# Dispatched rows as two f16 halves, with both experts and both gates in every row

### Which function is being tuned?

```python
x = x + tanh(g_xattn) * attention(ctx, ctx, layernorm(x))      # heads of 64 tokens, 16 batches
z = layernorm(x)
probs = softmax(z @ gate_w.T)
topk_probs, topk_idx = top_k(probs, 2)
h = gelu(z @ w1[:, e, :].T + b1[e])          # for both e of topk_idx
y = h @ w2[:, e, :].T + b2[e]
x = x + tanh(g_ffn) * sum_k(y * topk_probs)
```

### What does the change do?

A row is halved once, before it is sent: ScalarE writes the normalised row to `x2n`, makes its f16 high half and VectorE its low half, and both halves lie in the 128 words of the row. Behind them stand one result number per token, both gates and both experts' numbers (133 words instead of 130), so that one row serves both sends. The halves of groups 0 to 2 are made before the sends. The receiver transposes the loaded halves as they are; `split_rows` is gone. `gates_of` compares the tile's expert with the two in each row and makes the gate and the result number of every slot, once for tiles 0 to 7 and once for tiles 8 to 22.

```diff
-ROW = P + 2
-TARGET, GATE = P, P + 1
+TARGET, GATE, CHOSEN = P, P + 1, P + 3
+ROW, ROW_HOME = CHOSEN + TOP_K, CHOSEN + EXPERTS + 1
...
-    HIGH: [26.2, 30.8, 30.85, 34.5],
-    LOW: [27.25, 34.3],
+    HIGH: [18.25, 25.25, 29.45, 34.45],
+    LOW: [20.15, 27.25, 32.45],
...
         def send(pool, g, t):
             pool.wait_ge(row_ok, g + 1)
-            pool.wait_ge(rows_ok, t + 1)
+            pool.wait_ge(low_ok, g + 1)
             for k in range(TOP_K):
                 pool.indirect_dma_start(rows_dram, bass.IndirectOffsetOnAxis(ap=slot[:, t, k:k + 1], axis=0),
-                                        rows[:, t, k, :], None).then_inc(sent, 16)
+                                        rows[:, t, 0:ROW], None).then_inc(sent, 16)
...
-                    act.activation(row_f[:, t, :, 0:P], x1[:, t, None, :].to_broadcast((P, TOP_K, P)), ACT.Identity,
+                    act.activation(x2n[:, t, :], x1[:, t, :], ACT.Identity,
                                    bias=nbias[:, t:t + 1], scale=rstd2[:, t:t + 1]).then_inc(rows_ok, 1)
...
             def first_gated(t):
-                act.wait_ge(loaded[t], 16)
+                act.wait_ge(gates_ok, 1)
...
             def turn_rows(t):
-                pe.wait_ge(parts_ok, t - EARLY + 1)
+                pe.wait_ge(loaded[t], 16)
                 to = xs_ps[t % 2][:, :].bitcast(F16)
                 for c in range(2):
-                    mm = pe.transpose(to[:, c * P:(c + 1) * P], parts[:, t % XS, c, :], ident16[:])
+                    mm = pe.transpose(to[:, c * P:(c + 1) * P], in_16[:, t, c, :], ident16[:])
...
                     one_hots(0, 0, STARTS[2])
                     pads()
-                    rows_low(2)
                     one_hots(0, STARTS[2], STARTS[3])
                     rows_low(3)
...
-            def split_rows(t):
-                v.wait_ge(loaded[t], 16)
...
+            def gates_of(a, b, expert):
+                for t in range(a, b):
+                    v.wait_ge(loaded[t], 16)
+                n = then(v.tensor_tensor(mine[:, a:b, :], in_rows[:, a:b, CHOSEN:CHOSEN + TOP_K], expert[:, :, None].to_broadcast((P, b - a, TOP_K)),
+                                         ALU.is_equal))
+                v.wait_ge(dve, n)
+                then(v.tensor_tensor(slot_target[:, a:b], in_rows[:, a:b, TARGET], mine[:, a:b, 1], ALU.add))
+                n = then(v.tensor_tensor(my_gates[:, a:b, :], mine[:, a:b, :], in_f[:, a:b, GATE:GATE + TOP_K], ALU.mult))
+                v.wait_ge(dve, n)
+                v.tensor_reduce(slot_gate[:, a:b], my_gates[:, a:b, :], AX_X, ALU.add).then_inc(gates_ok, 1)
...
             for t in range(EARLY, N_TILES + 1):
                 if t + LAG < N_TILES:
                     copy_rows(t + LAG)
-                if t + LAG + 1 < N_TILES:
-                    split_rows(t + LAG + 1)
                 if t + 2 in (6, 7):
                     low_weights(t + 2)
+                if t == EARLY:
+                    gates_of(0, EXPERTS, tile_no[:, 0:EXPERTS, 0])
+                if t == EXPERTS:
+                    gates_of(EXPERTS, N_TILES, tile_e[:])
                 if t - 1 >= EARLY:
                     gated(t - 1)
```

More of the change, by code:

```diff
@@ L129, in gated_block @@
         region_row = sb("region_row", [P, max(SIZES), EXPERTS], BF16)
-        target = sb("target", [P, TILES, TOP_K], I32)
+        target = sb("target", [P, TILES], I32)
         pad_rows = sb("pad_rows", [P, ROW], I32)
@@ L195, in gated_block @@
         sorted_l = sb("sorted_l", [P, TILES, EXPERTS], F32)
-        index = sb("index", [P, TILES, EXPERTS], U32)
         choice = sb("choice", [P, TILES, TOP_K, EXPERTS], F32)
@@ L204, in gated_block @@
         slot = sb("slot", [P, TILES, TOP_K], U32)
-        rows = sb("rows", [P, TILES, TOP_K, ROW], I32)
+        x2n = sb("x2n", [P, TILES, P], F32)
+        rows = sb("rows", [P, TILES, ROW_HOME], I32)
         counts = sb("counts", [P, EXPERTS], F32)
@@ L225, in gated_block @@
         hot = sb("hot", [P, EARLY, TILES, SLOT_TILE], F16)
-        rows_16 = sb("rows_16", [P, TILES, 2, P], F16)
         xs_first = sb("xs_first", [P, EARLY, 2, SLOT_TILE], F16)
         in_rows = sb("in_rows", [P, N_TILES, ROW], I32)
-        parts = sb("parts", [P, XS, 2, P], F16)
+        mine = sb("mine", [P, N_TILES, TOP_K], F32)
+        my_gates = sb("my_gates", [P, N_TILES, TOP_K], F32)
+        slot_gate = sb("slot_gate", [P, N_TILES], F32)
+        slot_target = sb("slot_target", [P, N_TILES], U32)
         xs_t = sb("xs_t", [P, XS, 2, SLOT_TILE], F16)
@@ L238, in gated_block, with halves_of @@
         row_f, in_f = rows[:].bitcast(F32), in_rows[:].bitcast(F32)
+        index = rows[:].bitcast(U32)[:, :, CHOSEN:CHOSEN + EXPERTS]
+        def halves_of(words):
+            return words[:].bitcast(F16)[:, :, 0:2 * P].rearrange("p t (c d) -> p t c d", c=2)
+        row_16, in_16 = halves_of(rows), halves_of(in_rows)
         res = sb("res", [P, TILES, TOP_K, P], F32)
@@ L289, in gated_block @@
         loaded = [sem(f"loaded{t}") for t in range(N_TILES)]
-        parts_ok, xs_in_ps, xs_ok, hid_in_ps, hid_ok = sem("parts_ok"), sem("xs_in_ps"), sem("xs_ok"), sem("hid_in_ps"), sem("hid_ok")
+        gates_ok, xs_in_ps, xs_ok, hid_in_ps, hid_ok = sem("gates_ok"), sem("xs_in_ps"), sem("xs_ok"), sem("hid_in_ps"), sem("hid_ok")
         y_in_ps, y_ok = sem("y_in_ps"), sem("y_ok")
@@ L385, in _ @@
             pool.iota(region_i[:], [[REGION, EXPERTS]], base=FIRST_ROW, channel_multiplier=0).then_inc(iotas, 1)
-            pool.iota(target[:], [[TOP_K * P, TILES], [1, TOP_K]], base=0, channel_multiplier=TOP_K).then_inc(iotas, 1)
+            pool.iota(target[:], [[TOP_K * P, TILES]], base=0, channel_multiplier=TOP_K).then_inc(iotas, 1)
             pool.iota(tile_i[:], [[1, FURTHER], [0, EXPERTS]], base=0, channel_multiplier=0).then_inc(iotas, 1)
@@ L425, in _ @@
             pool.tensor_copy(slot_no[:], slot_i[:]).then_inc(numbers_set, 1)
-            pool.tensor_copy(rows[:, :, :, TARGET], target[:]).then_inc(numbers_set, 1)
+            pool.tensor_copy(rows[:, :, TARGET], target[:]).then_inc(numbers_set, 1)
             for i in range(len(PIECES)):
@@ L456, in _ @@
                     pool.wait_ge(y_ok, t - EARLY + 1)
-                pool.indirect_dma_start(results_dram, bass.IndirectOffsetOnAxis(ap=in_rows[:].bitcast(U32)[:, t, TARGET:TARGET + 1], axis=0),
+                pool.indirect_dma_start(results_dram, bass.IndirectOffsetOnAxis(ap=slot_target[:, t:t + 1], axis=0),
                                         y_sb[:, t, :], None, bounds_check=limit,
@@ L544, in rows_high @@
                 act.wait_ge(rows_ok, STARTS[g + 1])
-                act.activation(rows_16[:, group(g), 0, :], row_f[:, group(g), 0, 0:P], ACT.Copy).then_inc(high_ok, 1)
+                act.activation(row_16[:, group(g), 0, :], x2n[:, group(g), :], ACT.Copy).then_inc(high_ok, 1)
             def bias_high():
@@ L562, in first_gated @@
             def first_gated(t):
-                act.wait_ge(loaded[t], 16)
+                act.wait_ge(gates_ok, 1)
                 act.wait_ge(first_out_ok, t + 1)
-                act.activation(y_sb[:, t, :], y_sb[:, t, :], ACT.Copy, scale=in_f[:, t, GATE:GATE + 1]).then_inc(gated_ok, 1)
+                act.activation(y_sb[:, t, :], y_sb[:, t, :], ACT.Copy, scale=slot_gate[:, t:t + 1]).then_inc(gated_ok, 1)
             for step, g in ORDER:
@@ L754, in gather @@
                     for c in range(2):
-                        mm = pe.matmul(gather_ps[e % 2][:, c * P:(c + 1) * P], rows_16[:, t, c, :], hot[:, e, t, :],
+                        mm = pe.matmul(gather_ps[e % 2][:, c * P:(c + 1) * P], row_16[:, t, c, :], hot[:, e, t, :],
                                        start=t == 0 and c == 0, stop=t == TILES - 1 and c == 1)
@@ L949, in rows_low @@
                 v.wait_ge(high_ok, g + 1)
-                v.tensor_tensor(rows_16[:, group(g), 1, :], row_f[:, group(g), 0, 0:P], rows_16[:, group(g), 0, :], ALU.subtract).then_inc(low_ok, 1)
+                v.tensor_tensor(row_16[:, group(g), 1, :], x2n[:, group(g), :], row_16[:, group(g), 0, :], ALU.subtract).then_inc(low_ok, 1)
             def score_max(g):
@@ L1023, in gates @@
                 v.wait_ge(dve, n)
-                then(v.scalar_tensor_tensor(row_f[:, group(g), :, GATE], exps[:, group(g), 0:TOP_K], tanhs[:, 1:2],
+                then(v.scalar_tensor_tensor(row_f[:, group(g), GATE:GATE + TOP_K], exps[:, group(g), 0:TOP_K], tanhs[:, 1:2],
                                             exp_rec[:, group(g), None].to_broadcast((P, SIZES[g], TOP_K)), ALU.mult, ALU.mult))
@@ L1130, in table_rows @@
                 v.tensor_scalar(tile_rows[:], tile_base[:], float(SLOT_TILE), float(PAD_ROW), ALU.mult, ALU.min).then_inc(table_ok, 1)
-            def split_rows(t):
-                v.wait_ge(loaded[t], 16)
-                if t >= EARLY + XS:
-                    v.wait_ge(xs_in_ps, t - EARLY - XS + 1)
```

(15 more changed lines are left out.)

### What does the profiler show before the change?

One profiled execution on the slowest core, in us unless ns is written; L12 is line 12 of the kernel. 1 busy time (PEld: TensorE's weight loads), 2 busy tenths in 40 slices (PEclk: granted clock), 3 DMA queues, 4 the chain that ended last, 5 costly groups with the idle time before them and its releaser, 6 DMA issues.

```text
span 91.6 us, 2708 instructions
## 1 busy us (share of the span) xinstructions
PE 75.9 (83%) x812; PEld 66.7 (73%) x812; DVE 65.3 (71%) x307; ACT 57.1 (62%) x174; POOL 51.1 (56%) x82
## 2 busy tenths in 40 slices
PE   4987798865796457999999999999999999999400
PEld 1374476454772455999979999999999999999300
DVE  2179738998999899999987758479885664617360
ACT  4265689974878697569777867765775676440000
POOL 6975498007778777780000387787778756105150
PEclk9999999999555555579999999999999999999998
DMA  1999999791012112541465345511111110078043
GB/s 21 297 388 394 436 443 429 226 304 33 29 58 65 58 58 87 174 124 33 94 139 114 70 118 118 149 57 56 39 32 49 37 47 20 28 219 228 18 125 104
DMA packets 11662, 12.65 MB, mean 138 GB/s; under 512 B 1379, under 2 KB 10615, under 8 KB 11392
## 3 DMA queue, kind: packets, MB, share of 16 engines
q1 hardware_dynamic: 9840, 9.74, 33.5%
q0 software_dynamic: 1120, 2.12, 7.1%
q10 hardware_dynamic: 688, 0.61, 2.4%
HBM read 8.18 MB, written 4.48 MB: 138 GB/s over the span
## 4 chain that ended last, share of the span: by engine, by line
PE 43%; DVE 29%; DMA 15%; issue 4%; SPq 3%; ACT 1%; POOL 1%; POOLq 1%; DVEq 0%
PE bank L828 17%; DMA res<-results 6%; DMA ctx_sb<-in_ctx_t 6%; DVE hot L945 6%; PE bank L810 4%; PE bank L812 4%; PE bank L811 4%; PE bank L654 3%; DMA results<-y_sb,in_rows 2%; PE bank L794 2%; PE bank L703 2%; DVE x L969 2%; DVE w_lo L1071 2%; PE bank L672 2%; DVE stats L976 2%
## 5 line engine op out<-in xcount | busy, mean ns | idle before, releaser
L610 ACT ACTIVATE hid<-bank,wp 128x128 f32<-128x128 f32 x92 | 26.4, 367 | 13.2 <-PE bank L812 13.1
L457 POOL DMA_INDIRECT results<-y_sb,in_rows x19 | 19.2, 1013 | 16.7 <-ACT y_sb L566 10.4
L828 PE MATMUL bank<-w_sb,hid 128*128 (+1 forms) x184 | 25.8, 284 | 0.0
L828 PEld LDWEIGHTS bank<-w_sb,hid 128*128 128x128 f32 x184 | 22.7, 194 | 0.0
L373 POOL DMA_INDIRECT dispatched<-rows,slot x16 | 16.0, 998 | 9.4 <-DVE slot L1038 5.2
L810 PE MATMUL bank<-xs_t,w_hi 128*128 128x128 f16 x76 | 13.7, 219 | 0.0
L811 PE MATMUL bank<-xs_t,w_hi 128*128 128x128 f16 x76 | 13.7, 219 | 0.0
L812 PE MATMUL bank<-xs_t,w_lo 128*128 128x128 f16 x76 | 13.7, 219 | 0.0
L1145 DVE COPY xs_t<-bank 128x256 f16<-128x256 f16 x19 | 5.5, 291 | 8.8 <-PE bank L794 8.7
L810 PEld LDWEIGHTS bank<-xs_t,w_hi 128*128 (+1 forms) x76 | 7.4, 98 | 0.1
L811 PEld LDWEIGHTS bank<-xs_t,w_hi 128*128 (+1 forms) x76 | 7.4, 98 | 0.0
(11 more groups left out here) (174 smaller groups left out, 170.4 us busy)
## 6 DMA issues: line engine op xcount, KB each, us to landing
w_sb<-in_w SPq DMA_DIRECT2D x2, 2048.0 KB, 11.5
in_rows<-dispatched SPq DMA_DIRECT2D x23, 65.0 KB, 2.1
results<-zeros SPq DMA_DIRECT2D x1, 1024.0 KB, 5.2
res<-results SPq DMA_DIRECT2D x4, 256.0 KB, 4.5
dispatched<-pad_rows SPq DMA_DIRECT2D x9, 65.0 KB, 2.9
ctx_sb<-in_ctx_t SPq DMA_DIRECT2D x1, 512.0 KB, 5.5
wp<-in_wpack ACTq DMA_DIRECT2D x1, 342.0 KB, 3.5
results<-y_sb,in_rows POOLq DMA_INDIRECT x19
```

Source lines behind the costliest of these rows:

```text
L457: pool.indirect_dma_start(results_dram, bass.IndirectOffsetOnAxis(ap=in_rows[:].bitcast(U32)[:, t, TARGET:TARGET + 1], axis=0), y_sb[:, t, ...
L610: mm = act.activation(hid[:, t % HIDS, b, :], hid_ps[h % len(hid_ps)][:, (b % HALVES) * P:(b % HALVES + 1) * P], ACT.Gelu_apprx_tanh, bias ...
L828: mm = pe.matmul(to, hid[:, t % HIDS, b, :], w2_sb[:, e, b * P:(b + 1) * P], start=False, stop=b == BLOCKS - 1)
```

### What were the times without the change?

| what | value |
|---|---|
| median of 3 runs | 93.12 us (93.11 to 93.93) |
| span of the profiled execution | 91.6 us, 2,708 instructions |
| TensorE busy, whole span | 75.9 us (83%) |
| VectorE busy | 65.3 us (71%) |
| ScalarE busy | 57.1 us (62%) |
| GpSimd busy | 51.1 us (56%) |
| TensorE in 47.0 to 76.7 us | 29.67 us busy, granted clock 1.00 |
| VectorE in 47.0 to 76.7 us | 21.09 us busy |
| granted clock, 24 to 40 us | 0.50 to 0.51 |
| a load of dispatched rows (65 KB), issue to landing | 2.1 us median of 23 |
| `split_rows`: first half, second half | 0.22 and 0.29 us each at 46.3 us |
| TensorE's wait for VectorE's halves, after 36 us | 0.2 us in all |
| gating of one tile on VectorE | 0.345 us mean |

### Faster or slower?

The edit cost 6.1% of the run time.

The changed kernel takes 99.62 us in the median (four executions, 98.09 to 101.06) against 93.16 us before: it is slower, by a ratio of 1.0607 with a 95% interval of 1.0519 to 1.0696. The ratio is taken from the two shorter executions, as disturbed ones are left out. The trace is of the execution of 98.09 us; its span is 96.3 us against 91.6 us before, so it explains 4.7 us, and what the longer executions added is not traced.

A forecast was written before the change was run, and what follows sets the result against it. TensorE was taken as the limit from 47.0 to 76.7 us, busy 29.67 of 29.70 us. 93.1 + 0.3 (low half of group 0) + 1.5 (wait for fifteen loads) = 94.9 us, range 93.7 to 96.3.

The forecast's parts named there:

- The place and the direction: Wait for fifteen loads before tile 7's gating stops TensorE at tile 9's output; slower by over 1% given 0.78.
- the time of the loads: Loads of tiles 8 to 22: last landing near 59.4 us, 59.7 with the shift; TensorE then stands about 1.5 us.
- the front: VectorE's chain before the expert loop: group 0's low half, now ahead of its slots, adds 0.3 us.
- the high side: After TensorE's stall: a falling clock would cost one or two us more; no separate chance given.
- the removed halving buys nothing: Loop over tiles: VectorE's two halving instructions per tile (0.22 and 0.29 us) lie beside TensorE's chain, so removal gains nothing.

### Why the prediction found the wait and missed its size

The main cause of the loss is one wait: VectorE waits for all fifteen loads of tiles 8 to 22 before it makes their gates, inside its loop and ahead of the gating of tile 7, whose own gate is already made and whose PSUM bank the output of tile 9 needs. In the trace of the changed kernel VectorE stands 4.34 us there and TensorE 3.26 us. With the gates made in two calls, the first behind the gating of tile 7 and each when its loads have long landed, and everything else of the change kept, the kernel took 93.12 us against 92.71 us before (ratio 1.0027, 0.998 to 1.0074), where the change as it was took 99.62 us against 93.16. How much of this comes from the split and how much from the new place was not tried.

Point by point:

- **The place and the direction were right.** The forecast was that TensorE, busy 29.67 of 29.70 us in the loop over the tiles, has no slack, and that the one wait for fifteen loads would stop it at the output of tile 9. It did; the only other new wait was 0.38 us on the first loads, ahead of the loop.
- **The step that failed was the time of the loads.** The prediction moved them by its 0.3 us for the front, put the last landing at 59.7 us and sized TensorE's wait at 1.5 us. The fifteen issues ended at 59.98 us (57.60 before), VectorE went on at 61.66 us, and the wait was 3.26 us. All sixteen sends must land before the first load, and GpSimd's sends fell behind at three places: the start came 0.35 us later, the first sends of groups 1 and 2 stood 0.61 and 1.12 us behind their forerunners instead of 0.30, and the last two took 1.54 and 1.74 us instead of 0.96 and 1.25. The first sends of groups 1 and 2 are those that now wait for a group's low half as well; that this is what held them is an inference, and the longer last sends have no cause shown. Neither was tried by itself. There is a small slip in the same sum: the output of tile 9 was taken to begin at 58.93 us, where its second instruction stands; its first began at 58.71, so the forecast wait should have been 0.2 us longer.
- **The two add up to more than each alone.** The late sends without the single wait cost nothing that could be measured (the 1.0027 above, with at most 0.7% by its interval). The single wait put into the kernel before, with its early loads, stopped TensorE for 0.61 us in the trace; its time spread too widely for a verdict. The wait put together with the late loads made 3.26 us.
- **The clock was left out of the sum.** This is the second step that failed: a fall of the clock stood on the high side only, as one or two us, and counted nothing in the 94.9. After the 3.26 us of idle time TensorE started again at 62.70 us, and its granted clock was 0.56 from 64 to 65 us and 0.50, the 1.2 GHz level, from 65 to 67 us. Tiles 9 to 18 took 17.81 us instead of 16.06. With twelve unused matmuls run during the wait the clock stayed at 1.00 and they took 16.14 us, though TensorE was held up longer there (6.40 us from the output of tile 8 to that of tile 9, against 5.21). The Trainium skill, in "TensorE: Matmul & The Clock Gate", section "HAM oscillation — how this bites in real kernels", describes matmul loops in which each wait for data leaves the next stretch of work at half clock. The trace agrees in part: 1.7 us were lost behind one wait of 3.26 us, but here the work began at full clock (1.00 from 63 to 64 us) and the clock fell only after that.
- **The front was roughly right.** A low half ahead of the slots of group 0 was put at 0.3 us. It pushed VectorE's chain by 0.34 us. TensorE was 0.45 us late at the last matmuls that gather rows in SBUF (44.27 us against 43.82), stood 0.38 us on the first late loads where it had stood 0.18 us on the halving, and was 0.60 us late at tile 8. In the trace of the changed kernel the stretch at half clock in the front also begins about 3 us earlier (granted clock 0.87 from 19 to 20 us; before, 0.91 from 22 to 23 us); what that cost was not tried.
- **That the removed halving buys nothing was wrong by half a us.** Before, the gating of the last scattered tile stood behind the copy and the halving of a later tile: its output began at 74.77 us and the gating at 76.75, 1.98 us later. After, it is 80.51 and 82.03, 1.52 us: 0.46 us came off the path to the last scatter. Set against the 0.60 us of the front this would leave about 0.1 us where the wait is gone, an estimate; the kernel with the gates in two calls measured 0.4 us more than the kernel before in the median, and their interval does not tell that from nothing.

The sum of the trace, against the kernel before: 0.60 us of lag at tile 8, 3.39 more at tile 9, 1.75 of clock, 0.46 less at the last gating and 0.6 less in the tail (0.53 of it the load of the results, which varies from trace to trace) make 4.7 us. The prediction of 94.9 us (93.7 to 96.3) missed the traced execution's 98.09 us by the wait's size and the clock, 1.8 and 1.7 us; the smaller terms together took 0.3 us back. The other executions took up to 101.06 us; what they added stays open, with a mean granted clock from 0.848 to 0.894 over their spans against 0.868.

### What carries over to other kernels?

When work for many tiles is batched into one instruction, the batch waits for the last input and is due at its first use; place it by the landing of the last load, split it so that no part waits for what its first use does not need, and let nothing that is ready stand behind it in the same engine's program. When a change makes transfers start later, follow the shift through every issuing queue to the first wait that takes them all: neither lateness nor wait cost much alone here (nothing that could be measured, and 0.61 us of waiting in a trace). Price a wait of the engine at the limit with the clock behind it: here 1.7 us came on top of 3.3.

### What was not expected of the hardware?

The sends on GpSimd, 0.96 us each at a pitch of 1.27 us in the kernel before, did not keep that pitch once a group's sends waited for a VectorE instruction made shortly before: the low half of group 2 ended at 31.57 us (31.16 + 0.41), and the first send of that group began at 32.73 us, 1.16 us later, while the very first send began 0.31 us after the slots that it waited for (20.92 and 21.23 us). In the traces of two other kernels that keep the sends of the change the same gap of 1.12 us stood at the same send. What fills the time is not shown.

The fifteen loads from table rows took 10.05 to 11.68 us to issue over the five traces. With twelve unused matmuls run during the wait they took 11.68 us, and the wait on the last load ended later with them: TensorE's output of tile 9 followed the end of the issues by 2.89 us there (64.74 - 61.85) and by 2.72 us in the changed kernel (62.70 - 59.98).
